# Adjacency GNN on eight cores: a split first tile, an early table load, the second sample's layer 1 in f16, and new orders of the engines' work

## What was changed

- An activation without use is issued first on ScalarE, so that its function table is loaded then.
- The first x tile is loaded in two column halves, its statistics start per half, and it is normalised in two halves; `first` multiplies it half by half.
- The transposed raw weights go to two banks, and are copied in two halves.
- Sample 1 goes through layer 1 as f16 high and low parts, so H_F32 holds sample 0 alone, and RAW too.
- The products set aside, the splits and the bias additions are dealt anew among ScalarE, VectorE and GpSimd; all orders change, `bound_all` and the hubs among them. `gemm1_k0(2, 1)` comes before `hubs(0)`. The two halves of an output are separate steps. The smallest column sum and the doubts about the ranking are computed later.
- Branches for ACC and for more than one ranking group are added; with ACC empty and one group they emit nothing.

```diff
-    H_F32 = ((0, 0), (0, 1), (1, 0), (1, 1))
+    H_F32 = ((0, 0), (0, 1))
     G_F32 = ()
-    RAW = (0, 1)
-    ASIDE = (0, 1, 2, 3)
+    RAW = (0,)
+    ASIDE = ((0, 0), (0, 1), (1, 0), (1, 1), (2, 0), (2, 1), (3, 0), (3, 1))
     GROUPS = ((0, 1), (2, 3))
+
+    RANKS = ((0, 1, 2, 3),)
+    ACC = ()
+    assert all(len(group) == len(RANKS[0]) for group in RANKS)
+    RANK_OF = {n: z for z, group in enumerate(RANKS) for n in group}
...
+        ps_raw = [bank[:, 0:KT * P].rearrange("p (k s) -> p k s", k=KT) for bank in (ps_ring[2][:, 0], ps_cs)]
...
-        PE_ORDER = (('bias',), ('warm', 9), ('raw',), ('bound_row',),
-                    ('weights',), ('gemm1_k0', 0, 0), ('gemm1_k0', 0, 1), ('bound_all',),
-                    ('colsum', 0), ('gemm1_k1', 0, 0), ('colsum', 1), ('gemm1_k1', 0, 1),
-                    ('colsum', 2), ('gemm1_k0', 1, 0), ('colsum', 3), ('gemm1_k1', 1, 0),
-                    ('gemm1', 1, 1), ('gemm1', 2, 0), ('hubs', 0), ('gemm1', 2, 1),
-                    ('gemm1', 3, 0), ('gemm1_k0', 3, 1), ('hubs', 1), ('gemm1_k1', 3, 1),
-                    ('gemm2', 0, 0), ('flag',), ('gemm2', 0, 1), ('gemm2', 1, 0),
+        PE_ORDER = (('warm', 12), ('bias',), ('raw',), ('bound_row',),
+                    ('weights',), ('first',), ('colsum', 0), ('gemm1_k1', 0, 0),
+                    ('colsum', 1), ('gemm1_k1', 0, 1), ('colsum', 2), ('gemm1_k0', 1, 0),
+                    ('colsum', 3), ('bound_all',), ('gemm1_k1', 1, 0), ('gemm1', 1, 1),
+                    ('gemm1', 2, 0), ('gemm1_k0', 2, 1), ('hubs', 0), ('gemm1_k1', 2, 1),
+                    ('gemm1_k0', 3, 0), ('hubs', 1), ('gemm1_k1', 3, 0), ('gemm1', 3, 1),
+                    ('flag',), ('gemm2', 0, 0), ('gemm2', 0, 1), ('gemm2', 1, 0),
                     ('gemm2', 1, 1), ('gemm2', 2, 0), ('gemm2', 2, 1), ('gemm2', 3, 0),
                     ('gemm2', 3, 1))
-        WHOLE = [(step[0].split("_")[0],) + step[1:] for step in PE_ORDER
-                 if step[0] in ("gemm1_k0", "gemm1", "gemm2")]
+        WHOLE = [("gemm1", 0, m) for m in range(KT)]
+        WHOLE += [(step[0].split("_")[0],) + step[1:] for step in PE_ORDER
+                  if step[0] in ("gemm1_k0", "gemm1", "gemm2")]
         UNITS = [step + (z % RING,) for z, step in enumerate(WHOLE)]
         UNIT_OF = {step[:3]: step[3] for step in UNITS}
 
-        GEMM1_ORDER = [step[1:3] for step in UNITS if step[0] == "gemm1"]
+        GEMM1_ORDER = [step[1:3] for step in PE_ORDER if step[0] in ("gemm1_k1", "gemm1")]
...
             for k in range(KT):
                 eng.wait_ge(s_h[n][k], 1)
+            if n == 0:
+                eng.wait_ge(s_half, 1)
+                eng.tensor_tensor(hub_h[:, 0, 0, T:T + 1], half_sum[:, 0:1], half_sum[:, 1:2],
+                                  ALU.add).then_inc(s_hubs[n], 1)
             for t, v in enumerate(columns):
                 ins = eng.tensor_copy(hub_h[:, :, n, t:t + 1], h_f32[:, n, :, bass.ds(v, 1)])
...
-            sp.dma_start(x_sb[:, 0, 0], x[0, 0:P, :]).then_inc(x_in[0][0], 16)
+            sp.dma_start(x_sb[:, 0, 0, 0:HALF], x[0, 0:P, 0:HALF]).then_inc(x_half, 16)
+            sp.dma_start(x_sb[:, 0, 0, HALF:N], x[0, 0:P, HALF:N]).then_inc(x_in[0][0], 16)
             sp.dma_start(adj_sb[:, :, :], adj.rearrange("(m p) s -> p m s", p=P)).then_inc(in_adj, 16)
             for n, k in TILES[1:]:
                 sp.dma_start(x_sb[:, n, k], x[n, k * P:(k + 1) * P, :]).then_inc(x_in[n][k], 16)
...
             hubs = {}
             norm(0, 0)
             bound()
             norm(0, 1)
+            add_bias2(0, 0)
             norm(1, 0)
             norm(1, 1)
+            norm(2, 0)
+            h_high(1, 1)
             norm(2, 1)
-            norm(2, 0)
-            h_high(2, 1)
+            norm(3, 0)
             norm(3, 1)
-            norm(3, 0)
-            h_low(2, 1)
+            h_low(1, 1)
+            h_low(2, 0)
             scales()
-            h_low(2, 0)
             hubs[1] = hub_registers(pool, 1)
             hubs[0] = hub_registers(pool, 0)
             gather(pool, hubs[1], 1)
+            gather(pool, hubs[0], 0)
             hubs[2] = hub_registers(pool, 2)
-            gather(pool, hubs[0], 0)
             hubs[3] = hub_registers(pool, 3)
+            gather(pool, hubs[2], 2)
             gather(pool, hubs[3], 3)
-            gather(pool, hubs[2], 2)
             hub_values(0)
             set_hubs(0, hubs[0])
+            g_high(1, 0)
             hub_values(1)
-            g_high(1, 1)
             set_hubs(1, hubs[1])
+            g_high(2, 0)
             hub_values(2)
...
+            nc.scalar.activation(preload[:, :], eps_t[:, :], ACT.Copy)
...
-            def raw_back():
-
-                act.wait_ge(s_raw_t, 1)
-                nc.scalar.activation(w_raw[:, :, :].rearrange("p k s -> p (k s)"), ps_ring[0][:, 0], ACT.Copy
-                                     ).then_inc(s_raw, 1)
+            def raw_back(m):
+
+                act.wait_ge(s_raw_t, m + 1)
+                nc.scalar.activation(w_raw[:, :, m * P:(m + 1) * P], ps_raw[m], ACT.Copy
+                                     ).then_inc(s_raw[m], 1)
...
+            def h_half():
+
+                act.wait_ge(s_norm[0][0], 1)
+                nc.scalar.activation(h_f32[:, 0, 0, 0:HALF], x_sb[:, 0, 0, 0:HALF], ACT.Relu,
+                                     bias=nmr[:, 0, 0:1], scale=rstd[:, 0, 0:1],
+                                     accum_out=half_sum[:, 0:1]).then_inc(s_half, 1)
+
             def h_tile(n, k):
 
                 act.wait_ge(s_norm[n][k], 1)
+                if (n, k) == TILES[0]:
+
+                    nc.scalar.activation(h_f32[:, n, k, HALF:N], x_sb[:, n, k, HALF:N], ACT.Relu,
+                                         bias=nmr[:, n, k:k + 1], scale=rstd[:, n, k:k + 1],
+                                         accum_out=half_sum[:, 1:2]).then_inc(s_h[n][k], 1)
+                    return
...
-            raw_back()
+            raw_back(0)
+            raw_back(1)
             weights_scaled()
+            h_half()
             h_tile(0, 0)
             weights_high()
-            add_bias2(0, 0)
             h_tile(0, 1)
             h_tile(1, 0)
             h_tile(1, 1)
+            h_tile(2, 0)
+            h_high(1, 0)
             h_tile(2, 1)
+            h_tile(3, 0)
+            h_tile(3, 1)
+            h_high(2, 0)
+            set_aside(0, 1)
+            colsum_back(0)
+            add_bias2(0, 1)
+            set_aside(1, 0)
+            h_high(3, 1)
+            h_high(3, 0)
+            add_bias2(3, 0)
             add_bias2(1, 0)
-            h_tile(2, 0)
-            h_tile(3, 1)
-            h_tile(3, 0)
-            h_high(2, 0)
-            colsum_back()
-            add_bias2(0, 1)
-            add_bias2(2, 1)
-            h_high(3, 0)
-            add_bias2(1, 1)
-            h_high(3, 1)
-            add_bias2(3, 1)
             set_aside(2, 0)
             g_tile(0, 0)
             g_tile(0, 1)
-            g_high(0, 0)
             g_high(0, 1)
+            set_aside(2, 1)
+            g_tile(1, 0)
             g_tile(1, 1)
-            g_tile(1, 0)
-            g_high(1, 0)
+            g_high(1, 1)
             set_aside(3, 0)
             set_aside(3, 1)
             g_tile(2, 0)
+            g_tile(3, 1)
             g_tile(2, 1)
             g_high(2, 1)
-            g_high(2, 0)
-            g_tile(3, 1)
             g_tile(3, 0)
-            g_high(3, 1)
+            g_high(3, 0)
+            add_bias2(2, 1)
+            add_bias2(1, 1)
+            add_bias2(3, 1)
             add_bias2(2, 0)
-            add_bias2(3, 0)
...
-                dve.wait_ge(x_in[n][k], 16)
+                dve.wait_ge(x_half if (n, k, hf) == (0, 0, 0) else x_in[n][k], 16)
...
+            def least(z):
+
+                last = QUAD * (NQ - 1) + RB
+                dve.wait_ge(s_csread, NQ * (z + 1))
+                V.tensor_reduce(fv_min[0:last, z:z + 1], ps_cs[0:last, 0:QW], AX.X, ALU.min).then_inc(s_csmin, 1)
+
+            def doubts(z):
+
+                rows = slice(0, RB)
+                last = QUAD * (NQ - 1) + RB
+                dve.wait_ge(s_csmin, z + 1)
+                V.tensor_scalar(flags[0:last, z, 0:1], fv_min[0:last, z:z + 1], 0.0, None, ALU.is_le
+                                ).then_inc(s_flagrows, 1)
...
+            def output(n, m, part):
 
                 dve.wait_ge(s_xb[n][m], 1)
-                for z, cols in enumerate(pieces(n, m)):
+                for z, cols in list(enumerate(pieces(n, m)))[(0, 1)[part]:(1, None)[part]]:
 
...
+            bn_end(0, 1)
             bn_part(1, 0, 0)
-            bn_end(0, 1)
             bn_part(1, 0, 1)
             bn_part(1, 1, 0)
             bn_end(1, 0)
             bn_part(1, 1, 1)
+            bn_part(2, 0, 0)
+            bn_end(1, 1)
+            bn_part(2, 0, 1)
+            bn_end(2, 0)
+            bn_part(2, 1, 0)
+            bn_part(2, 1, 1)
+            bn_part(3, 0, 0)
+            bn_end(2, 1)
```

(160 more changed lines are left out.)

73 lines of the change are left out of this document (45 added, 28 removed).

## What the kernel has to compute

```python
def reference(x, adj, L0_gnn_b1, L0_gnn_b2):       # x: 32 x 256 x 1024 f32, adj: 256 x 256
    h = jnp.maximum(_layernorm(x, axis=-1), 0.0)
    x = x + _L0_gnn_ref(h, adj, L0_gnn_b1, adj, L0_gnn_b2)   # adj serves as W1 and as W2
    return x
...
            fv = x.mean(axis=1)                     # per sample, 1024 means
            sim = nf[:, :, None] * nf[:, None, :]   # nf = fv / |fv|
            _, idx = jax.lax.top_k(sim, kk + 1)     # kk = 8
            idx = idx[..., 1:]
...                                                 # symmetric 0/1 adjacency, diagonal 1
            deg = adj.sum(axis=2, keepdims=True)
            h = x @ W.T + b
            return jnp.einsum('bij,bjh->bih', adj / deg, h)
...
        h = jax.nn.relu(_gc(xr, adj, W1, b1))
        h = _gc(h, adj, W2, b2)
        return jnp.swapaxes(h, 1, 2)
```

## Baseline

| | |
|---|---|
| median of 3 runs | 78.83 us (78.36 to 79.16) |
| the profiled execution | 78.08 us, its span 76.3 us |
| spans of the cores | 75.1 to 76.3 us |
| PE busy | 62.4 us (82%) |
| DVE busy | 54.1 us (71%) |
| ACT busy | 45.2 us (59%) |
| POOL busy | 32.0 us (42%) |
| PE on the chain that ended last | 70% |
| HBM | 4.46 MB read, 4.19 MB written |

### One profiled run, no edit

How to read it: one execution, slowest core, us unless ns; L and a number is a source line. 1 busy time by engine, 2 the same in 40 slices (tenths; PEclk the granted TensorE clock), 3 DMA queues, 4 the chain that set the end, 5 groups by cost and what they waited for, 6 DMA issues and landing times.

```text
span 76.3 us, 1122 instructions; the slowest of 8 cores (75.1 to 76.3 us)
## 1 busy us (share of the span) xinstructions
PE 62.4 (82%) x294; PEld 30.7 (40%) x294; DVE 54.1 (71%) x124; ACT 45.2 (59%) x61; POOL 32.0 (42%) x133
## 2 busy tenths in 40 slices
PE   0049942899999999999719999999999999999700
PEld 0049912443334334443216334644444444444500
DVE  4618599589946423895925949479999999996700
ACT  0000069999999901999941999989999970000000
POOL 5001615727588989003597040482198810500000
PEclk9999999999999999999999569999999999999999
DMA  0899999971000000000000000000005192099852
GB/s 1 269 168 275 288 342 337 307 292 60 0 0 0 0 0 9 4 0 4 0 0 0 0 4 0 0 0 0 9 32 243 60 402 92 28 395 400 287 208 79
DMA packets 3025, 8.76 MB, mean 115 GB/s; under 512 B 324, under 2 KB 840, under 8 KB 3016
## 3 DMA queue, kind: packets, MB, share of 16 engines
q1 hardware_dynamic: 3008, 8.65, 33.6%
q10 hardware_dynamic: 8, 0.00, 0.0%
HBM read 4.46 MB, written 4.19 MB: 113 GB/s over the span
## 4 chain that ended last, share of the span: by engine, by line
PE 70%; ACT 5%; DVE 5%; DMA 4%; POOLq 4%; issue 4%; POOL 2%; ACTq 1%; DVEq 0%
PE ps_ring L1099 27%; PE ps_ring L1069 27%; PE ps_ring L1146 5%; PE ps_cs L1033 5%; DMA bias_rows<-b 4%; POOLq L299 3%; PE ps_mv L1130 2%; POOL hub_h L307 2%; DVE rank_idx L755 2%; ACT L500 2%; ACT h_f L519 2%; PE ps_ring L1023 1%; ACT w_scaled L494 1%; DVE best L742 1%; ACT w_raw L500 1%
## 5 line engine op out<-in xcount | busy, mean ns | idle before, releaser
L1099 PE MATMUL ps_ring<-g_split,w_t 128*128 128x512 f16 (+1 forms) x102 | 21.1, 367 | 0.0
L1069 PE MATMUL ps_ring<-h_f,w_raw 128*128 128x512 f32 x32 | 16.9, 670 | 0.2 <-ACT h_f L519 0.2
L1099 PEld LDWEIGHTS ps_ring<-g_split,w_t 128*128 128x128 f16 x102 | 9.9, 98 | 10.8 <-issue 0.3
L1069 PE MATMUL ps_ring<-h_split,w_t 128*128 128x512 f16 x48 | 12.5, 421 | 0.0
L828 DVE SCALAR_TENSOR_TENSOR h_f<-ps_ring,sc,x_sb 128x512 f32<-128x512 f32 (+1 forms) x17 | 11.2, 712 | 1.1 <-PE ps_ring L1099 1.0
L692 DVE BATCH_NORM_STATS2 stats<-x_sb 128x6 f32<-128x512 f32 x16 | 10.2, 671 | 2.1 <-DMA x_sb<-x 2.0
L819 DVE SCALAR_TENSOR_TENSOR g_split<-g_f,hub_g,g_split 128x1024 f16<-128x1024 f32 x8 | 10.0, 1276 | 0.0
L519 ACT ACTIVATE h_f<-x_sb,nmr,rstd 128x1024 f32<-128x1024 f32 x8 | 9.8, 1231 | 0.2 <-POOL nmr L373 0.2
L1069 PEld LDWEIGHTS ps_ring<-h_f,w_raw 128*128 128x128 f32 x32 | 6.4, 213 | 8.6 <-issue 8.6
L719 DVE COPY g_f<-ps_ring 128x1024 f32<-128x1024 f32 x5 | 6.0, 1223 | 4.5 <-PE ps_ring L1069 4.5
L531 ACT ACTIVATE x_sb<-x_sb,bias_t 128x1024 f32<-128x1024 f32 x8 | 8.9, 1134 | 0.0
(11 more groups left out here) (98 smaller groups left out, 64.7 us busy)
## 6 DMA issues: line engine op xcount, KB each, us to landing
x_sb<-x SPq DMA_DIRECT2D x8, 512.0 KB, 10.3
out<-h_f SPq DMA_DIRECT2D x6, 512.0 KB, 2.8
out<-h_f SPq DMA_DIRECT2D x3, 256.0 KB, 2.7
adj_sb<-adj SPq DMA_DIRECT2D x1, 256.0 KB, 6.2
out<-h_f SPq DMA_DIRECT2D x2, 128.0 KB, 3.1
bias_rows<-b ACTq DMA_DIRECT2D x2, 1.0 KB
```

The costliest lines, as they stand in the source:

```text
L1069: ins = MM(unit("gemm1", n, m)[:, hf], w[:, m * P:(m + 1) * P], src[:, hf * HALF:(hf + 1) * HALF], start=k == 0 and z == 0, stop=k == KT - ...
L1099: ins = MM(place(n, m, cols), w[:, m * P:(m + 1) * P], src[:, cols], start=z == 0, stop=z == len(terms) - 1)
```

## Measured

Change in run time: +0.65%.

The changed kernel took 79.02 us (median of 20 runs), the kernel before 78.66 us (median of 20 runs beside them). The ratio is 1.0065, with a 95% interval from 1.0038 to 1.0091: a little slower, where 75.5 us had been forecast. The profiled execution took 79.64 us, and its span on the slowest core is 77.4 us (75.4 to 77.4 us over the cores).

A forecast was written before the change was run, and what follows sets the result against it. TensorE was taken to bound the kernel, waiting mainly for the ranking before the hub products. Savings of 2.9 + 0.7 + 1.3 = 4.9 us, against 1.5 to 2 us of new waits, gave 3.3 net: 75.5 us, 8 in 10 between 73.6 and 77.8.

The forecast's parts named there:

- the start: Up to TensorE's first product: table load of 1.28 us off the chain, half-tile normalising about half a us; 1.9 us earlier.
- the ranking chain: From the last column sums to the hub products: gathering the first two samples ahead of sample 2's registers saves 0.7 us.
- The wait in layer 2: Before sample 2's layer 2: TensorE has less work ahead, VectorE and ScalarE as much as before; 1.5 to 2 us new waits.
- From there to the last column sums, 1.0 us less: First product to last column sums: sample 1's f16 half saves 0.6 us, moving the bound's product behind them 0.3 to 0.4.
- 1.3 us less between the hub products and layer 2: TensorE behind the hubs: f16 savings let half a product (1.3 us) move ahead of the hubs.
- The prediction's way to the other side: Layer 2: denser VectorE and ScalarE orders delay every sample's hub columns by some 1.5 us, four samples; 79.9 us.

## Review

### Why the prediction was wrong

75.5 us was forecast and 79.02 us measured, outside the range of 73.6 to 77.8. The last product ends at 71.28 us, 0.36 us later than before (70.92, means of the eight cores), where the forecast had it 3.3 us earlier. Times are such means unless a core is named.

**The main cause of the measured time: VectorE's big instructions hold GpSimd's small copies at two places on TensorE's path.** The new orders put VectorE's instructions with two SBUF inputs (they make the f16 low parts of the inputs of layers 1 and 2), or in a fast cast, beside GpSimd's gather of the hub columns and beside its setting of sample 2's hub columns in the input of layer 2. Eight copies that take 1.05 us alone took 3.06 and 2.68 us. The kernel before had one such hold on the path, of 1.0 us, in the gather: its first eight copies took 1.05 us, and of the next eight one took 1.20 us in place of 0.19. With two waits added to VectorE, so that it starts those instructions behind the copies, and nothing else changed, the copies took 1.04 and 1.05 us and the kernel 76.96 us, 0.9774 of the kernel before, where the changed kernel is at 1.0065. The last product then ends 2.83 us earlier: 2.06 us at the hub products (TensorE's pass of the hub columns through layer 1) and 1.55 us in layer 2, less 0.78 us lost between the two, where the postponed instructions meet the next copies and TensorE waits 0.5 to 0.6 us. The Trainium skill has the rule: "GPSIMD Engine Reference", section "Specifications", says that GpSimd's SBUF interfaces are shared with VectorE and that instructions in a two-port mode or with two SBUF inputs contend for them. The traces agree, also in what is not held: beside a VectorE copy out of PSUM the eight copies took 1.05 us.

**The step that failed most: the start.** By the prediction's own sum, 2.45 of the 3.66 us between forecast and measurement are the first product's, and 1.24 us the ranking chain's, in which the hold in the gather grew by 1.0 us. The wait in layer 2 had a term of about its size, for another reason.

Step by step:

- *The first product was to come 1.9 us earlier.* Failed: it came 0.55 us later (13.92 against 13.37). The table load did leave this place, but the change also put 12 warming products ahead of the bias transpose on TensorE. VectorE's order begins with the copy of those biases, so its first statistics moved from 5.14 to 8.99 us. The prediction has no term for who waits on TensorE's first steps. With the transpose first again, and 9 warming products, the first product came at 11.12 us, 2.25 us earlier than before, and the kernel took 78.44 us (ratio 0.9978). How much of that is the order and how much the three warming products fewer was not tried apart.
- *From there to the last column sums, 1.0 us less* (0.6 for the f16 half of sample 1, 0.4 for the bound's product). Right in the mean: 14.78 in place of 15.77 us. The two parts were not measured apart, and the single cores of the kernel before lie between 14.70 and 16.74 us.
- *The ranking chain was to be 0.7 us shorter.* Failed: from the end of the column sums to the hub products it grew from 10.03 to 10.57 us. The register loads of sample 2 did move out of the way, but the hold in the gather grew from 1.0 to 2.0 us. With VectorE's waits the chain is 8.73 us, 1.3 us shorter than before.
- *1.3 us less between the hub products and layer 2.* The mean fell from 10.31 to 9.36 us, 0.95 us, which looks nearly right and is luck. The work did move (30 f16 matmuls stand there in place of 36). But in the kernel before, four cores took 11.15 us with part of the stretch at the lower clock (30 matmuls in 8.32 us in place of 6.64), and the other four 9.47 us. Seven cores of the changed kernel took 9.24 us, at the upper clock: 0.23 us less. TensorE waits 0.79 us of them for VectorE's flags, which the new order asks for ahead of layer 2. No run tried the flags elsewhere.
- *1.5 to 2 us of new waits in layer 2.* Nearly right in size: the wait grew from 0.20 to 1.58 us, and layer 2 as a whole from 21.44 to 22.65 us. Wrong in its reason: the prediction counted VectorE's and ScalarE's work and found it too much for the time. With the same work and only VectorE's waits for GpSimd added, the wait in layer 2 is 0, and the copies are released at the same distance from the start of layer 2 (9.3 us). Not the amount of work set it, but which instruction runs beside GpSimd's copies.

The sum closes: 0.55 − 0.99 + 0.54 − 0.95 + 1.21 = 0.36 us. The prediction's way to the other side, the hub columns of every sample late by 1.5 us and 79.9 us in all, comes near the measured time, but not by its mechanism: TensorE waited inside layer 2 once, for sample 2.

**What the late start hides.** Putting the transpose first gains 2.2 us at the hub products but 1.1 us at the end. GpSimd's computation of the scales then meets VectorE's instructions on all eight cores, and the gather starts 4.10 us after the ranking ends, where it was 2.61 us in the mean. TensorE waits 3.4 us for the gather, and on all eight cores the granted clock is at its lower level (1.2 GHz) for part of the time behind it, 0.50 to 0.58 between 39 and 41 us: the next twelve matmuls took 4.0 us or more, not 2.75. Moving the bound and the scales ahead alone gave nothing (79.00 us, ratio 1.0058), and the last column sums ended 0.53 us later, as the bound's product stands before them again. Both together, without VectorE's waits, end the last product 2.05 us earlier and give 77.45 us (0.9884). These gains and those of VectorE's waits add up, and a little over: with all three the last product ends 5.18 us earlier than in the changed kernel, against 2.05 and 2.83 us, and the kernel takes 74.21 us (0.9448), a larger gain than was forecast.

### What to carry to other kernels

When orders are changed on an engine that runs strictly in order, follow the first instruction of each engine that waits on it: a few hundred nanoseconds of setup behind a filler that is meant to be free can hold another engine for microseconds. When GpSimd's small copies are on the critical path, look at what VectorE does at the same moment, and keep its instructions with two SBUF inputs and its fast casts out of those stretches; a wait that looks like lost time can be the gain, as here 2.9%. But follow the postponed work too: here it met the next copies, and cost 0.78 us of what the wait had gained. And read the stage times on every core: the page is that of the slowest one. The 4.1 us from ranking to gather held on it alone in the changed kernel (2.4 to 2.5 us on the seven others), and moving the scales ahead gained nothing there; with the earlier start it was 4.1 us on all eight.

### What the runs showed of the hardware

- A GpSimd instruction of 0.19 to 0.27 us that meets a VectorE instruction with two SBUF inputs ends 0.05 to 0.13 us behind it, after up to 1.35 us. Of a run of eight copies only the one that meets it is held (1.19 us in place of 0.19), and two such instructions back to back hold one copy each (3.06 us for the eight). VectorE's 0.64 us TENSOR_TENSOR that makes the low part of the weights has one of its two inputs in PSUM, and beside it a GpSimd TENSOR_SCALAR took its usual 0.26 us.
- VectorE's FIND_INDEX8 holds GpSimd too, although its row has one input shape (4x1032). In the changed kernel, core 0, GpSimd's instruction at 31.04 us takes 0.27 us alone and would have ended long before the cast at 32.18 us; FIND_INDEX8 ran from 31.03 us, and the instruction ended at 32.97 us, behind both. In the kernel with the transpose first the same happened on all eight cores.
- The granted clock behind TensorE's standstill before the hub products: in the two kernels with the transpose first and without VectorE's waits, which stood still for 2.75 to 3.5 us, it fell to its lower level (1.2 GHz) on 15 of 16 cores, and one core with 2.75 us kept the upper one (2.4 GHz). In the changed kernel it kept the upper level on the seven cores that stood still for 2.3 to 2.4 us, and fell on the eighth, with 3.06 us; with the bound and the scales early alone it was kept on all eight, with 2.4 to 2.5 us. But in the kernel before, with 2.1 to 2.2 us of standstill, it fell on four of the eight cores (30 matmuls in 8.32 us against 6.64). Why some cores of one kernel are let off stays open.
